# Q and K of chunks 2 and 3 made ahead of step 0, and the weight sums begun one step later

## The chip, the cores and the metric

The kernel runs on the 8 cores of one Trainium2 chip. Each core takes one of the 8 sequences of the batch and needs nothing from the others. The time is that of the slowest core, in device microseconds, as the median of several runs.

## The reference

One layer: a linear attention of higher order with a residual and a layer norm, and then a gated FFN with quantized weights and activations, again with residual and layer norm. Cut to what is computed:

```python
# attention, per head, over the 4096 positions t of a sequence
G    = G + k_t * (k_t @ C_QV)          # outer product
S_K  = S_K + k_t k_t^T
C_QV = C_QV + q_t v_t^T
o_t  = q_t @ (S_K @ C_QV - G)
x = layernorm(x + concat(o) @ W_o)

# FFN
wq(w)   = clip(round(w / mean|w|), -1, 1) * mean|w|        # weights: three values
aq(x)   = round to 8 bits by the row's max|x|
bitlinear(x, w) = aq(x) @ wq(w)^T
y = layernorm(x + bitlinear(silu(bitlinear(x, w_gate)) * bitlinear(x, w_up), w_down))
```

There are 16 heads of 64, a hidden size of 1024 and an inner size of 4096. `mean|w|` is taken over a whole weight matrix, so all of the FFN weights have to be read once (the sums) before any of them can be quantized.

## The kernel before

The sequence is cut into 32 chunks of 128 positions (`NC` = 32). The program of each engine is written out by hand, with semaphores between them. Attention is a loop `for i in range(-2, NC)` that is the same on every engine, and a step `i` works on several chunks at a time: on TensorE (`tensor`, line 577) it makes, in this order, the U scores of chunk i, the projection Q of chunk i+2 (`proj_T`, 64 matmuls), the B scores of chunk i+1, the projection K of chunk i+2 (64 matmuls), the output O of chunk i, x2 and the projection V of chunk i+1 (16 matmuls of 512 columns), the two states, the transposes, and the product with W_o of chunk i (`wo`). Steps -2 and -1 fill this pipeline: `q_chunks(-2)` gives chunks 0 and 1, and K0 and K1 are made in steps -2 and -1.

ScalarE (`scalar`) copies the results of each of these from PSUM to SBUF, in the order of the step. VectorE (`vector`) multiplies the U and the B scores with a mask (`masked`, four operations each), adds the residual of chunk i-1, takes its statistics and normalises it. A result in PSUM lies in one of six banks that are given out in turn (`bank_table`).

Q of chunk c is kept in `qT[c % 3]`, K in `kT[c % 2]`, and the inputs come as `xTb`, two chunks in one tile, of which there are two.

Into the same steps go the sums over the FFN weights: 48 blocks of 1 MB, block k in step i where `sums_at(i)` has it. Odd blocks are summed by ScalarE, even ones by VectorE. ScalarE does the first of its sums in a step early (`pump(i, True)`, between the copies of Q and of K) and the rest at the end of the step (`pump(i, False)`); VectorE does its at the end of a step. The blocks lie in six places of the tiles `wgs` and `wus`, which are otherwise empty until step 14; the upper part of `wus` is not used by them.

GpSimd's queue issues the loads of the weights, of `xTb` and of the blocks, one after the other: a load of a block waits until the sum that frees its place is done, and everything behind it on that queue waits too. A load of `xTb` waits until V of the chunks in that place is made. The SP queue loads x for the residual and stores the result of attention.

From step 13 on the FFN weights are read again and quantized, and from the end of attention the FFN runs, whose order the change doesn't touch.

Of the kernel before, what the change touches and what calls it, by code (L numbers as in the profile page):

```python
# [9 lines left out]
BF16 = mybir.dt.bfloat16  # L10
# [14 lines left out]
NC = 32  # L25
# [31 lines left out]

def sums_at(i):

    lo, hi = (min(max(k, 0), 14) * 48 // 14 for k in (i, i + 1))  # L60
    return range(lo, hi)


# [15 lines left out]

def q_chunks(i):  # L80

    return [0, 1] if i == -2 else [] if i == -1 else [i + 2] if i + 2 < NC else []


def bank_table():

    banks = {}

    def use(kind, c, n):
        if 0 <= c < NC:  # L90
            for k in range(n):
                banks[kind, c, k] = len(banks) % 6

    for i in range(-2, NC):
        use("U", i, 4)
        if i == 14:
            use("sum", 0, 1)
        for c in q_chunks(i):
            use("Q", c, 2)
        use("B", i + 1, 4)  # L100
        use("K", i + 2, 2)
        if i >= NC - 2:
            use("G", 2 * (i - NC + 2), 1)
            use("P", 2 * (i - NC + 2), 1)
        use("O", i, 2)
        if i >= NC - 2:
            use("G", 2 * (i - NC + 2) + 1, 1)
            use("P", 2 * (i - NC + 2) + 1, 1)
        use("X", i + 1, 2)
        use("V", i + 1, 2)  # L110
        use("xT", i + 1, 1)
        use("kt", i + 2, 1)
        use("W", i, 2)
    return banks
# [7 lines left out]
def build_program():  # L122
# [6 lines left out]
    wv_d = nc.dram_tensor("wv", [D, D], F32, kind="ExternalInput").ap()  # L129
# [15 lines left out]
    with ExitStack() as st:  # L145
# [5 lines left out]
        def sems(name, n):  # L151
# [292 lines left out]
        def gpsimd(eng):  # L444
# [92 lines left out]

            xT_load(0)
            w_load(d_wq, wq_sb, wq_d)
            w_load(d_wk, wk_sb, wk_d)  # L540
            w_load(d_wv, wv_sb, wv_d, (0,))
            xT_load(1)
            w_load(d_wv, wv_sb, wv_d, (1,))
            for i in range(-2, NC + 1):
                if i % 2 == 1 and (i + 3) // 2 < 16 and i > 0:
                    xT_load((i + 3) // 2)
# [30 lines left out]
        def tensor(eng):  # L577
# [41 lines left out]
            def k_T(c):  # L619

                b = take("kt", c, 0).ap().bitcast(BF16)
                e.wait_ge(s_K, 2 * c + 2)
                for p in range(8):
                    mm = eng.transpose(b[:, p * 128:(p + 1) * 128],
                                       kT[c % 2][:, p * 128:(p + 1) * 128], ident[:])
                mm.then_inc(t_kt, 1)
                give("kt", c, 0, s_kt, c + 1)

# [9 lines left out]
            def scores(kind, c, lhs, done, out_sem):  # L638

                for r in range(2):  # L640
                    be, bo = take(kind, c, 2 * r), take(kind, c, 2 * r + 1)
                    for pp in range(4):
                        p = 4 * r + pp
                        sl = slice(p * 128, (p + 1) * 128)
                        for j, b in ((0, be), (1, bo)):
                            ro = slice(64 * j, 64 * j + 64)
                            mm = eng.matmul(b[:, pp * 128:(pp + 1) * 128], lhs[ro, sl],  # L647
                                            qT[c % 3][ro, sl], start=True, stop=True)
                            if pp == 3:
                                mm.then_inc(done, 1)  # L650
                    give(kind, c, 2 * r, out_sem, 4 * c + 2 * r + 1)
                    give(kind, c, 2 * r + 1, out_sem, 4 * c + 2 * r + 2)

            def x2(c):

                for r in range(2):
                    b = take("X", c, r)
                    e.wait_ge(v_B, 4 * c + 2 * r + 2)
                    e.wait_ge(s_kt, c + 1)
                    e.wait_ge(s_S, 2 * c)  # L660
                    for pp in range(4):
                        p = 4 * r + pp
                        sl = slice(p * 128, (p + 1) * 128)
                        eng.matmul(b[:, pp * 128:(pp + 1) * 128], qT[c % 3][:, sl], skb[:, sl],
                                   start=(pp == 0), stop=False)
                        for j in range(2):
                            bo = (2 * r + j) * 512 + pp * 128
                            ho = p * 128 + 64 * j
                            mm = eng.matmul(b[:, pp * 128 + 64 * j:pp * 128 + 64 * j + 64],
                                            bts[:, bo:bo + 128], kc[:, ho:ho + 64],  # L670
                                            start=False, stop=(pp == 3 and j == 1))
                    mm.then_inc(t_X, 1)
                    give("X", c, r, s_X, 2 * c + r + 1)

            def o_T(c):

                for r in range(2):
                    b = take("O", c, r)
                    e.wait_ge(s_D, 2 * c)
                    for pp in range(4):  # L680
                        sl = slice((4 * r + pp) * 128, (4 * r + pp + 1) * 128)
                        eng.matmul(b[:, pp * 128:(pp + 1) * 128], db[:, sl], qT[c % 3][:, sl],
                                   start=(pp == 0), stop=(pp == 3), skip_group_check=True)
                    e.wait_ge(v_U, 4 * c + 2 * r + 2)
                    e.wait_ge(s_V, 2 * c + 2)
                    for pp in range(4):
                        for j in range(2):
                            bo = (2 * r + j) * 512 + pp * 128
                            ho = (4 * r + pp) * 128 + 64 * j
                            mm = eng.matmul(b[64 * j:64 * j + 64, pp * 128:(pp + 1) * 128],  # L690
                                            vc[c % 2][:, ho:ho + 64], uts[:, bo:bo + 128],
                                            start=False, stop=(pp == 3), skip_group_check=True)
                    mm.then_inc(t_O, 1)
                    give("O", c, r, s_O, 2 * c + r + 1)
# [159 lines left out]
            for i in range(-2, NC):  # L854
                cur, nxt, far = i >= 0, 0 <= i + 1 < NC, i + 2 < NC
                if cur:
                    e.wait_ge(s_XT, i + 1)
                    scores("U", i, x2T, t_U, v_U)
                if i == 14:
                    e.wait_ge(v_sc, 1)  # L860
                    eng.matmul(take("sum", 0, 0)[:, 0:3], ones[:], p0sum[:], start=True, stop=True
                               ).then_inc(t_sum, 1)
                    give("sum", 0, 0, v_sc, 2)
                for c in q_chunks(i):
                    proj_T("Q", c, wq_sb, d_wq, t_Q, s_Q)
                if nxt:
                    e.wait_ge(s_Q, 2 * i + 4)
                    e.wait_ge(s_K, 2 * i + 4)
                    scores("B", i + 1, kT[(i + 1) % 2], t_B, v_B)
                if far:  # L870
                    proj_T("K", i + 2, wk_sb, d_wk, t_K, s_K)
                if i >= NC - 2:
                    gate_up_0(0, 2 * (i - NC + 2))
                if cur:
                    o_T(i)
                if i >= NC - 2:
                    gate_up_0(0, 2 * (i - NC + 2) + 1)
                if nxt:
                    x2(i + 1)
                    v_proj(i + 1)  # L880
                if cur and nxt:
                    e.wait_ge(s_D, 2 * i)
                    state(i, pD, x2s[i % 2], vc[i % 2], t_D)
                if nxt and i + 1 < NC - 1:
                    e.wait_ge(s_S, 2 * (i + 1))
                    state(i + 1, pS, kc, kc, t_S)
                if nxt:
                    x2_T(i + 1)
                if far:
                    k_T(i + 2)  # L890
                if cur:
                    wo(i)
# [413 lines left out]
        def scalar(eng):  # L1306
# [100 lines left out]
            for i in range(-2, NC):  # L1407
                cur, nxt, far = i >= 0, 0 <= i + 1 < NC, i + 2 < NC
                for c in q_chunks(i):

                    e.wait_ge(t_O, 2 * i)
                    copies("Q", c, qT[c % 3], t_Q, s_Q)
                if i != NC - 2:
                    pump(i, True)
                if far:
                    e.wait_ge(t_B, 4 * (i + 1))
                    e.wait_ge(t_kt, i + 1)
                    copies("K", i + 2, kT[i % 2], t_K, s_K)
                if i >= NC - 2:
                    silu0(0, 2 * (i - NC + 2))  # L1420
                if cur:
# [18 lines left out]
                if far:  # L1440
                    e.wait_ge(t_X, 2 * (i + 2))
                    e.wait_ge(t_S, i + 2)
                    copy_T("kt", i + 2, kc, t_kt, s_kt)
                if i == NC - 2:
                    pump(i, True)
                pump(i, False)

# [78 lines left out]
```

## Time and profile before

| | us |
|---|---|
| median of 3 runs | 2034.79 |
| lowest, highest | 2031.06, 2038.64 |
| profiled execution | 2039.7 |
| its span on the slowest core (5) | 2038.1 |
| spans of the eight cores | 2017.0 to 2038.1 |
| TensorE busy | 1896.5 (93%) |
| VectorE busy | 1217.5 (60%) |
| ScalarE busy | 944.8 (46%) |
| GpSimd busy | 367.6 (18%) |
| mean granted clock of TensorE | 0.978 |

The profile is of one execution, and its times count from the first instruction of the core. The span is from the first to the last instruction; 1.6 us of the execution's time lie outside of it. TensorE is busy nearly throughout, but the first 100 us are the poorest stretch: of each 20 us TensorE was busy for 0.00, 12.48, 10.88, 13.04 and 12.40 us, and for all of the next 20.

### The profile page before, as it was taken

How to read it: one execution, taken by the hardware profiler on the slowest of the kernel's cores; microseconds unless marked ns; L12 is line 12 of the kernel's file. 1: busy time of each engine (PE TensorE's matmuls, PEld its weight loads, DVE VectorE, ACT ScalarE, POOL GpSimd, SP SyncE). 2: the span in 40 equal slices, each digit the busy share in tenths (PEclk: the TensorE clock that was granted, in tenths of full speed). 3: DMA queues.
4: the chain of work that ended last, by engine and by line, in shares of the span. 5: the costliest groups of instructions: out<-in, count | busy, mean ns of one | idle time of the engine just before them, and what ended most of it. 6: DMA issues, size and time to landing. Idle time of an engine off the chain costs nothing.

```text
span 2038.1 us, 40475 instructions; the slowest of 8 cores (2017.0 to 2038.1 us)
## 1 busy us (share of the span) xinstructions
PE 1896.5 (93%) x14882; PEld 1025.8 (50%) x14882; DVE 1217.5 (60%) x1836; ACT 944.8 (46%) x1261; POOL 367.6 (18%) x444
## 2 busy tenths in 40 slices
PE   3699999899998787999999999999999999999997
PEld 3477777677776433444444444444444444444443
DVE  0265665777876648876556556556556556555553
ACT  1366667576765532335334434434434444344340
POOL 2011111122221127401111102102112112111110
PEclk9899999999998888999999999999999999999999
DMA  9989797577767624263562662652753653644636
GB/s 145 246 220 259 228 263 227 156 207 226 224 204 209 201 77 124 47 155 92 146 145 88 161 141 77 175 124 84 159 137 93 161 125 103 155 115 123 145 81 178
DMA packets 263264, 317.37 MB, mean 156 GB/s; under 512 B 176928, under 2 KB 205728, under 8 KB 258976
## 3 DMA queue, kind: packets, MB, share of 16 engines
q1 hardware_dynamic: 215328, 197.34, 36.9%
q0 software_dynamic: 47744, 117.45, 22.6%
q8 instruction: 123, 2.02, 0.4%
q14 instruction: 69, 0.57, 0.1%
HBM read 251.82 MB, written 37.75 MB: 142 GB/s over the span
## 4 chain that ended last, share of the span: by engine, by line
PE 85%; DMA 6%; DVE 4%; issue 3%; another core or an unknown queue 1%; ACT 1%; POOL 0%; SPq 0%; DVEq 0%; POOLq 0%; ACTq 0%
PE pb L779 24%; PE pb L842 16%; PE pb L600 10%; PE pS L779 7%; PE pb L613 5%; PE pb L714 4%; PE pb L724 3%; PE pD L842 3%; PE pS L842 3%; PE pD L779 2%; DMA wk_sb<-wk 2%; PE pb L647 1%; DMA w_hbm<-p0w 1%; DMA s1x<-s_hbm 1%
## 5 line engine op out<-in xcount | busy, mean ns | idle before, releaser
L842 PE MATMUL pb<-ring,hqT 128*128 128x512 fp8e4 x1536 | 418.6, 379 | 4.1 <-DVE ht L1061 4.1
L842 PEld LDWEIGHTS pb<-ring,hqT 128*128 128x128 f16 x1536 | 149.8, 98 | 189.3 <-issue 10.6
L779 PE MATMUL pb<-wgs,xA 128*128 128x512 fp8e4 x896 | 229.7, 378 | 7.6 <-DVE ht L1061 0.9
L536 POOL TENSOR_TENSOR ht<-ht,hq 128x512 f32<-128x512 f32 x112 | 141.6, 1265 | 499.9 <-ACT hq L1382 499.9
L1403 ACT ACTIVATE ht<-ht,cons,qm 128x1024 f32<-128x1024 f32 x128 | 148.5, 1231 | 96.0 <-DVE qm L1116 89.6
L1061 DVE TENSOR_TENSOR ht<-pb,ht 128x512 f32<-128x512 f32 x128 | 88.5, 692 | 154.9 <-ACT ht L1363 101.0
L779 PE MATMUL pb<-wus,xS 128*128 128x512 fp8e4 x672 | 172.5, 379 | 0.0
L600 PE MATMUL pb<-xTb,wq_sb 128*128 128x128 bf16 x2048 | 131.7, 230 | 43.6 <-DMA wq_sb<-wq 25.7
L1363 ACT ACTIVATE ht<-pb,cons,xsc 128x512 f32<-128x512 f32 x128 | 99.5, 777 | 150.9 <-PE pb L779 102.7
L1124 DVE TENSOR_SCALAR hq<-ht 128x1024 f16<-128x1024 f32 x128 | 95.0, 748 | 107.7 <-DMA hqT<-hq 77.4
L1096 DVE TENSOR_REDUCE amp<-ht 128x1 f32<-128x1024 f32 x128 | 154.9, 1210 | 1.8
L600 PEld LDWEIGHTS pb<-xTb,wq_sb 128*128 128x128 bf16 x2048 | 126.5, 104 | 47.2 <-issue 45.1
L779 PEld LDWEIGHTS pb<-wgs,xA 128*128 128x128 f16 x896 | 81.6, 97 | 132.8 <-issue 46.6
L613 PE MATMUL pb<-wv_sb,xTb 128*128 128x512 bf16 x512 | 120.4, 390 | 24.5 <-ACT kT L1336 15.9
L600 PE MATMUL pb<-xTb,wk_sb 128*128 128x128 bf16 x2048 | 123.4, 222 | 9.2 <-DMA wk_sb<-wk 4.7
L600 PEld LDWEIGHTS pb<-xTb,wk_sb 128*128 128x128 bf16 x2048 | 117.6, 99 | 13.0 <-issue 9.9
L714 PE MATMUL pb<-wo_sb,oT 128*128 128x512 bf16 x512 | 115.7, 379 | 0.0
L779 PE MATMUL pb<-wT,xA 128*128 128x512 fp8e4 x448 | 115.0, 379 | 0.7
L779 PE MATMUL pS<-wT,xA 128*128 128x512 fp8e4 x448 | 114.9, 379 | 0.7
L978 DVE TENSOR_TENSOR bts<-pb,trium_sb 128x512 bf16<-128x512 f32 x128 | 79.5, 684 | 54.1 <-PE pb L647 54.1
L1390 ACT COPY pb<-pb 128x512 f32<-128x512 f32 x56 | 31.9, 570 | 171.5 <-PE pb L779 171.5
L1390 ACT COPY pS<-pb 128x512 f32<-128x512 f32 x56 | 31.9, 570 | 170.1 <-PE pb L779 170.1
(145 smaller groups left out, 3037.4 us busy)
## 6 DMA issues: line engine op xcount, KB each, us to landing
ring<-w_hbm SPq DMA_DIRECT2D x128, 512.0 KB, 4.7
x_c<-x SPq DMA_DIRECT2D x32, 512.0 KB, 6.9
s_hbm<-x_c SPq DMA_DIRECT2D x32, 512.0 KB, 6.0
p0in<-wg POOLq DMA_DIRECT2D x32, 512.0 KB, 6.9
p0in<-wu POOLq DMA_DIRECT2D x32, 512.0 KB, 6.4
p0in<-wd POOLq DMA_DIRECT2D x32, 512.0 KB, 5.2
s1x<-s_hbm SPq DMA_DIRECT2D x32, 512.0 KB, 3.6
r2t<-s_hbm SPq DMA_DIRECT2D x32, 512.0 KB, 5.1
```

The lines of the kernel that those rows point to most:

```text
L536: eng.tensor_tensor(hsl, hsl, gsc[p % 2], ALU.mult).then_inc(p_m1, 1)
L600: mm = eng.matmul(b[:, pp * 128:(pp + 1) * 128], w_sb[:, ic * D + p * 128:ic * D + (p + 1) * 128], xTb[c // 2 % 2][:, ic * 256 + xo:ic * 2 ...
L613: mm = eng.matmul(b[:], xTb[c // 2 % 2][:, ic * 256 + xo:ic * 256 + xo + 128], wv_sb[:, ic * D + r * 512:ic * D + r * 512 + 512], start=(i ...
L714: mm = eng.matmul(b[:], oT[:, p * 128:(p + 1) * 128], wo_sb[:, p * D + r * 512:p * D + r * 512 + 512], start=(p == 0), stop=(p == 7))
L779: mm = eng.matmul(bank[:], xo[:, x0 + ic * 128:x0 + (ic + 1) * 128], wsb[:, w0 + ic * step:w0 + ic * step + 512], start=first and ic == 0, ...
L842: mm = eng.matmul(bk[r][:], hqT[k][:, kt * 128:(kt + 1) * 128], ring[l % 4][:, wo_:wo_ + 512], start=(kt == 0), stop=(kt == 31))
L978: eng.tensor_tensor(dst[:, g * 512:(g + 1) * 512], pb[BANK[kind, c, g]][:], trium[:], ALU.mult).then_inc(out_sem, 1)
L1061: eng.tensor_tensor(hsl, up[:], hsl, ALU.mult).then_inc(v_m0, 1)
L1096: eng.reduce_max(amp[:, 4 * k + j:4 * k + j + 1], ht[k][:, j * 1024:(j + 1) * 1024], axis=AX.X, apply_absolute_value=True).then_inc(v_am, 1)
L1124: eng.tensor_scalar(hq[g % 4][:], ht[k][:, j * 1024:(j + 1) * 1024], -MAGIC, None, ALU.add).then_inc(v_q2, 1)
L1363: eng.activation(ht[0][:, p * 512:(p + 1) * 512], gate[:], AF.Silu, bias=CZERO, scale=xsc[:, 2 * (c % 4):2 * (c % 4) + 1]).then_inc(s_g0, 1)
L1403: eng.activation(hsl, hsl, AF.Identity, bias=CMAGIC, scale=qm[:, k:k + 1]).then_inc(s_q1, 1)
```

## The change

Q of chunks 2 and 3 is made in step -2 and K of chunks 2 and 3 in step -1; steps 0 and 1 then have neither. Their copies of Q3, K2 and K3 lie in the part of `wus` that the blocks don't use. The load of `xTb` for chunks 2 and 3 is issued ahead of wk and not between the two halves of wv. The 48 sums are spread over steps 1 to 13, not 0 to 13, and in steps 1 and 2 both of ScalarE's come at the end of the step.

```diff
 def sums_at(i):
-    lo, hi = (min(max(k, 0), 14) * 48 // 14 for k in (i, i + 1))
+    lo, hi = (min(max(k - 1, 0), 13) * 48 // 13 for k in (i, i + 1))
     return range(lo, hi)
...
 def q_chunks(i):
-    return [0, 1] if i == -2 else [] if i == -1 else [i + 2] if i + 2 < NC else []
+    return [0, 1, 2, 3] if i == -2 else [i + 2] if 2 <= i < NC - 2 else []
+
+
+def k_chunks(i):
+
+    return [0] if i == -2 else [1, 2, 3] if i == -1 else [i + 2] if 2 <= i < NC - 2 else []
...
+        q_c = [qT[c % 3] for c in range(NC)]
+        k_c = [kT[c % 2] for c in range(NC)]
+        q_c[3], k_c[2], k_c[3] = (wus.ap().bitcast(BF16)[:, 8192 + 1024 * b:9216 + 1024 * b]
+                                  for b in range(3))
...
             xT_load(0)
             w_load(d_wq, wq_sb, wq_d)
+            xT_load(1)
             w_load(d_wk, wk_sb, wk_d)
-            w_load(d_wv, wv_sb, wv_d, (0,))
-            xT_load(1)
-            w_load(d_wv, wv_sb, wv_d, (1,))
+            w_load(d_wv, wv_sb, wv_d)
...
-                if far:
-                    proj_T("K", i + 2, wk_sb, d_wk, t_K, s_K)
+                for c in k_chunks(i):
+                    proj_T("K", c, wk_sb, d_wk, t_K, s_K)
...
-                if i != NC - 2:
+                if 2 < i != NC - 2:
                     pump(i, True)
-                if far:
-                    e.wait_ge(t_B, 4 * (i + 1))
-                    e.wait_ge(t_kt, i + 1)
-                    copies("K", i + 2, kT[i % 2], t_K, s_K)
+                for c in k_chunks(i):
+                    if i >= 0:
+                        e.wait_ge(t_B, 4 * (c - 1))
+                        e.wait_ge(t_kt, c - 1)
+                    copies("K", c, k_c[c], t_K, s_K)
...
-                if i == NC - 2:
+                if i <= 2 or i == NC - 2:
                     pump(i, True)
                 pump(i, False)
```

How this moves instructions, at three places. In the rows, `wq_sb` marks a projection Q and `wk_sb` a projection K, `bts` and `uts` the masked B and U scores, and `pb` a bank of PSUM.

On GpSimd, from the first load to the loads of step 2, before (`wgs<-wg` and `wus<-wg` are loads of blocks):

```order
L460 DMA xTb0<-xT 128x8x256
L451 DMA wq_sb<-wq 128x8x512 x2
L451 DMA wk_sb<-wk 128x8x512 x2
L451 DMA wv_sb<-wv 128x8x512
L460 DMA xTb1<-xT 128x8x256
L451 DMA wv_sb<-wv 128x8x512
L451 DMA wo_sb<-wo 128x8x512 x2
L471 DMA wgs<-wg 128x2048 x4
L471 DMA wus<-wg 128x2048 x2
L471 DMA wgs<-wg 128x2048 x2
L460 DMA xTb0<-xT 128x8x256
```

and now, up to the load of `xTb` for chunks 6 and 7:

```order
L461 DMA wq_sb<-wq 128x8x512 x2
L470 DMA xTb1<-xT 128x8x256
L461 DMA wk_sb<-wk 128x8x512 x2
L461 DMA wv_sb<-wv 128x8x512 x2
...
L481 DMA wgs<-wg 128x2048 x4
L481 DMA wus<-wg 128x2048
L470 DMA xTb0<-xT 128x8x256
...
L481 DMA wgs<-wg 128x2048 x2
L481 DMA wus<-wg 128x2048 x2
L470 DMA xTb1<-xT 128x8x256
```

The load of `xTb1` has moved ahead of wk, that of `xTb0` for chunks 4 and 5 ahead of the loads of blocks 5 to 7, and the next one stands behind the loads of blocks 8 to 11.

On TensorE, in steps -2 and -1, before:

```order
L600 MATMUL pb<-xTb,wq_sb 128x128 x128
L600 MATMUL pb<-xTb,wk_sb 128x128 x64
L624 MATMUL pb<-ident_sb,kT 128x128 x8
L647 MATMUL pb<-qT,kT 128x128 x16
L600 MATMUL pb<-xTb,wk_sb 128x128 x64
```

and now:

```order
L609 MATMUL pb<-xTb,wq_sb 128x128 x256
L609 MATMUL pb<-xTb,wk_sb 128x128 x64
L633 MATMUL pb<-ident_sb,kT 128x128 x8
L656 MATMUL pb<-qT,kT 128x128 x16
L609 MATMUL pb<-xTb,wk_sb 128x128 x192
```

Two projections Q and two projections K more stand ahead of V of chunk 0.

On ScalarE, from the end of step -1 to the copies of step 1, before (line 1311 is a weight sum):

```order
L1341 COPY x2T<-pb 128x1024
L1341 COPY kc<-pb 128x1024
L1336 CAST qT<-pb 128x512 x2
L1311 ACTIVATE wgs,p0acc<-wgs,cons 128x2048
L1336 CAST kT<-pb 128x512 x2
L1336 CAST oT<-pb 128x512 x2
L1336 CAST x2s<-pb 128x512 x2
```

and now, from the end of step -1 and then from the end of step 1 to the end of step 2 (line 1320 is a weight sum):

```order
L1350 COPY kc<-pb 128x1024
L1345 CAST oT<-pb 128x512 x2
L1345 CAST x2s<-pb 128x512 x2
...
L1350 COPY kc<-pb 128x1024
L1320 ACTIVATE wgs,p0acc<-wgs,cons 128x2048
L1345 CAST qT<-pb 128x512 x2
L1345 CAST kT<-pb 128x512 x2
...
L1350 COPY kc<-pb 128x1024
L1320 ACTIVATE wgs,p0acc<-wgs,cons 128x2048
L1320 ACTIVATE wus,p0acc<-wus,cons 128x2048
```

Step 0 has no sum any more, step 1 has one at its end, and step 2 has both of its sums behind all its copies.

## Rows read from the trace of the kernel before

**Rows 1.** The page: the chain that ended last, by engine.

```profile
PE 85%; DMA 6%; DVE 4%; issue 3%; another core or an unknown queue 1%; ACT 1%; POOL 0%; SPq 0%; DVEq 0%; POOLq 0%; ACTq 0%
```

**Rows 2.** Timeline of TensorE, core 5: start us, us, operation [idle before <-releaser].

```profile
36.66 1.95 PE L600 MATMUL pb<-xTb,wk_sb 128*128 128x128 bf16 x32 [0.40 <-DMA wk_sb<-wk]
42.93 3.40 PE L600 MATMUL pb<-xTb,wk_sb 128*128 128x128 bf16 x32 [4.33 <-DMA wk_sb<-wk]
...
48.24 3.75 PE L600 MATMUL pb<-xTb,wk_sb 128*128 128x128 bf16 x64
...
52.74 1.89 PE L613 MATMUL pb<-wv_sb,xTb 128*128 128x512 bf16 x8
63.31 3.44 PE L613 MATMUL pb<-wv_sb,xTb 128*128 128x512 bf16 x8 [8.68 <-DMA wv_sb<-wv]
...
69.69 0.63 PE L647 MATMUL pb<-qT,x2T 64*128 64x128 bf16 x16 [1.57 <-ACT x2T L1341]
...
77.30 3.17 PE L600 MATMUL pb<-xTb,wk_sb 128*128 128x128 bf16 x54 [2.08 <-issue]
...
90.34 5.31 PE L613 MATMUL pb<-wv_sb,xTb 128*128 128x512 bf16 x16 [7.60 <-ACT kT L1336]
...
97.11 3.62 PE L714 MATMUL pb<-wo_sb,oT 128*128 128x512 bf16 x16
...
119.91 0.62 PE L647 MATMUL pb<-qT,x2T 64*128 64x128 bf16 x16
```

**Rows 3.** Timeline of ScalarE, core 5: the sums of blocks 1 and 5.

```profile
87.63 2.00 ACT L1311 ACTIVATE wgs<-wgs,cons 128x2048 f32<-128x2048 f32 x1 [12.95 <-DMA wgs<-wg]
...
119.71 2.02 ACT L1311 ACTIVATE wus<-wus,cons 128x2048 f32<-128x2048 f32 x1
```

**Rows 4.** Timeline of VectorE, core 5: masks in steps 0 and 1, statistics between.

```profile
70.18 2.48 DVE L978 TENSOR_TENSOR uts<-pb,trium_sb 128x512 bf16<-128x512 f32 x4 [19.50 <-PE pb L647]
...
101.44 2.48 DVE L978 TENSOR_TENSOR uts<-pb,trium_sb 128x512 bf16<-128x512 f32 x4
103.83 1.28 DVE L993 BATCH_NORM_STATS2 bn<-x_c 128x6 f32<-128x512 f32 x2
...
105.39 2.48 DVE L978 TENSOR_TENSOR bts<-pb,trium_sb 128x512 bf16<-128x512 f32 x4
```

**Rows 5.** Timeline of GpSimd, core 5: when loads were issued.

```profile
6.18 0.92 POOL L451 DMA_DIRECT2D wv_sb<-wv  x1
7.04 0.93 POOL L460 DMA_DIRECT2D xTb<-xT  x1
...
12.62 1.15 POOL L471 DMA_DIRECT2D wus<-wg  x2
...
96.20 0.89 POOL L460 DMA_DIRECT2D xTb<-xT  x1 [5.40 <-PE pb L613]
...
134.72 0.91 POOL L460 DMA_DIRECT2D xTb<-xT  x1 [1.34 <-PE pb L613]
```

**Rows 6.** Issue to landing (last number, us) of these five, in that order.

```profile
wv_sb<-wv POOLq DMA_DIRECT2D x1, 1024.0 KB, 42.1
xTb<-xT POOLq DMA_DIRECT2D x1, 512.0 KB, 50.0
wus<-wg POOLq DMA_DIRECT2D x1, 1024.0 KB, 83.8
xTb<-xT POOLq DMA_DIRECT2D x1, 512.0 KB, 11.0
xTb<-xT POOLq DMA_DIRECT2D x1, 512.0 KB, 18.4
```

**Rows 7.** Busy time of each engine in a stretch; PEclk is the granted clock.

```profile
core 5: us, PE busy (x) PEld busy (x) DVE busy (x) ACT busy (x) POOL busy (x), PEclk, DMA share, GB/s
40.00:45.00 5.00, 2.07 (x20) 2.10 (x21) 0.00 (x0) 0.00 (x0) 0.00 (x0) 0.76 1.02 131
```

**Rows 8.** Waits of VectorE in 560 to 780 us: total us, times, longest.

```profile
DVE p0w L947 <- DMA w_hbm<-p0w: 22.4, 7, 4.9
```

More of the change, by code:

```diff
@@ L100, in bank_table @@
         use("B", i + 1, 4)
-        use("K", i + 2, 2)
+        for c in k_chunks(i):
+            use("K", c, 2)
         if i >= NC - 2:
@@ L624, in k_T @@
                     mm = eng.transpose(b[:, p * 128:(p + 1) * 128],
-                                       kT[c % 2][:, p * 128:(p + 1) * 128], ident[:])
+                                       k_c[c][:, p * 128:(p + 1) * 128], ident[:])
                 mm.then_inc(t_kt, 1)
@@ L647, in scores @@
                             mm = eng.matmul(b[:, pp * 128:(pp + 1) * 128], lhs[ro, sl],
-                                            qT[c % 3][ro, sl], start=True, stop=True)
+                                            q_c[c][ro, sl], start=True, stop=True)
                             if pp == 3:
@@ L663, in x2 @@
                         sl = slice(p * 128, (p + 1) * 128)
-                        eng.matmul(b[:, pp * 128:(pp + 1) * 128], qT[c % 3][:, sl], skb[:, sl],
+                        eng.matmul(b[:, pp * 128:(pp + 1) * 128], q_c[c][:, sl], skb[:, sl],
                                    start=(pp == 0), stop=False)
@@ L681, in o_T @@
                         sl = slice((4 * r + pp) * 128, (4 * r + pp + 1) * 128)
-                        eng.matmul(b[:, pp * 128:(pp + 1) * 128], db[:, sl], qT[c % 3][:, sl],
+                        eng.matmul(b[:, pp * 128:(pp + 1) * 128], db[:, sl], q_c[c][:, sl],
                                    start=(pp == 0), stop=(pp == 3), skip_group_check=True)
@@ L868, in tensor @@
                     e.wait_ge(s_K, 2 * i + 4)
-                    scores("B", i + 1, kT[(i + 1) % 2], t_B, v_B)
-                if far:
-                    proj_T("K", i + 2, wk_sb, d_wk, t_K, s_K)
+                    scores("B", i + 1, k_c[i + 1], t_B, v_B)
+                for c in k_chunks(i):
+                    proj_T("K", c, wk_sb, d_wk, t_K, s_K)
                 if i >= NC - 2:
@@ L1411, in scalar @@
                     e.wait_ge(t_O, 2 * i)
-                    copies("Q", c, qT[c % 3], t_Q, s_Q)
-                if i != NC - 2:
+                    copies("Q", c, q_c[c], t_Q, s_Q)
+                if 2 < i != NC - 2:
                     pump(i, True)
-                if far:
-                    e.wait_ge(t_B, 4 * (i + 1))
-                    e.wait_ge(t_kt, i + 1)
-                    copies("K", i + 2, kT[i % 2], t_K, s_K)
+                for c in k_chunks(i):
+                    if i >= 0:
+                        e.wait_ge(t_B, 4 * (c - 1))
+                        e.wait_ge(t_kt, c - 1)
+                    copies("K", c, k_c[c], t_K, s_K)
                 if i >= NC - 2:
```

## The prediction

> **What bounds the kernel now.** I read the page first. Its chain of work that ended last lies to 85% on TensorE and to 6% on DMA [rows 1], so time is mostly TensorE's own work, and a change of order can only win where TensorE waits. I then read TensorE's timeline of the first 120 us on core 5, the slowest core. It shows three pieces. Up to 63.3 us TensorE follows the weights: it waits 4.3 us for the second half of wk and 8.7 us for the second half of wv, which it gets at 63.3 us [rows 2]. Step 0 starts with the U scores at 69.7 us and ends where wo(0) ends, at 100.7 us; it takes 31.0 us and has a wait of 7.6 us for ScalarE in front of V1 and one of 2.1 us for "issue" inside K2 [rows 2]. Step 1 runs from there to 119.9 us: 19.2 us, the pitch of a step in which TensorE never waits [rows 2]. ScalarE's row tells why step 0 waited: it stood 12.95 us at the sum of block 1 of the FFN weights, whose load landed at 87.6 us, and the copies of K2, O0 and X1 are queued behind that sum [rows 3].
>
> So the places to cost are: the time to the first U scores, the 31.0 us of step 0, step 1, and what the early steps then ask of the DMA queue. Later steps have the same TensorE work before and after.
>
> **Up to the first U scores: a loss.** The GpSimd queue is served in order. The landings are 6.18 + 42.1 = 48.3 us for the first half of wv, 7.04 + 50.0 = 57.0 us for xT of chunks 2 and 3, and 63.3 us for the second half of wv [rows 2, 5, 6]. From the second half of wk at 42.9 us to 63.3 us, 20.4 us passed for two weight halves and this xT. A weight half takes 6.3 us (36.7 to 42.9 us, for wk [rows 2]), which leaves 7.8 us for xT; its own slot reads 8.7 us (57.0 - 48.3). I take 7.8 us, the value that adds up. The change puts xT in front of wk, so wk's halves land at 44.5 and 50.7 us, and wv's second half stays at 63.3 us, since the bytes ahead of it are the same.
>
> TensorE fills the time before 50.7 us with Q2 and Q3 (128 matmuls, 7.4 us) and the first half of K0; xT lands 6.3 us before 44.5 us, so all of this ends by 38.2 + 7.4 + 1.95 = 47.6 us. These 7.4 us are free, hidden by the wk load. The second half of K0 then runs from 50.7 us, in 3.40 us as before, when it also followed a wait of 4 us [rows 2]: 54.1 us. K1 follows 1.9 us later (48.24 against 46.33 [rows 2]): 56.0 us. Now come K1, K2, K3, 3.7 us each, where before only K1 stood: 67.1 us. x2(0) takes 0.75 us (51.99 to 52.74), V0 two halves of 1.8 us (16 matmuls of this size take 3.6 us in wo), and the U scores start 2.9 us after V0's end, as at 66.75 to 69.69 us [rows 2]. That is 74.4 us, against 69.7 us: **4.7 us lost**. K1 to K3 cover the wait for wv altogether, and overrun it.
>
> **Step 0: the gain.** Without Q2 and K2, and with no weight sum on either ScalarE or VectorE, VectorE's masks pace it. They start 0.5 us after the U scores do; four U masks take 2.5 us and four B masks 2.5 us [rows 4], 5.5 us in all. O(0) lies beside the B masks. The second half of x2(1) takes 0.4 us more, V1 3.6 us, and from V1's end to wo's end it is 5.0 us as before (95.65 to 100.7 us [rows 2]). Step 0 comes to 14.5 us in place of 31.0 us: **16.5 us gained**. wo(0) starts at about 86 us; the wo load, queued ahead of the sums, is in before the sum that landed at 87.6 us and its predecessor, so it does not hold.
>
> **Step 1.** It loses Q3 and K3, 7.4 us of TensorE time, but VectorE is what is late next. Its U masks begin 0.8 us after the step does (101.44 us) and end at 3.2 us; the statistics take 1.5 us (103.83 to 105.39), and the four B masks end at 7.2 us [rows 4]. Then come 0.4 for x2, 3.6 for V2 and 5.0 to the end: 16.2 us against 19.2 us, **3.0 us gained**, so more than half of the 7.4 us turns into waits for masks.
>
> **What the moved sums and loads cost.** Sums 0 to 2 go from step 0 to step 1 and sit at the end of both queues, where their data is long in. On GpSimd, xT of chunks 4 and 5 was issued at 96.20 us behind the load of sum 7, and is now issued at V1's end; it stands behind the load of sum 4, which lands at 12.62 + 83.8 = 96.4 us [rows 5, 6]. With 7.8 us it is in at 104.2 us, and Q4 wants it at 74.4 + 14.5 + 16.2 + 0.6 = 105.7 us, later still with the term below. This is free by 1.5 us or more.
>
> xT of chunks 6 and 7 is less well covered. It now stands on GpSimd behind the load of sum 11, which waits for ScalarE's sum 5, and in step 2 both of ScalarE's sums are late. A late sum starts 19.0 us into a step (119.71 - 100.7) and each takes 2.2 us with its readout [rows 3]; the second is done at 23.4 us, and xT is issued at about 24.0 us from the start of step 2. Q6 wants it at 2 x 19.2 + 0.6 = 39.0 us, 15.0 us later. The same tile, issued at 134.72 us behind three sum loads, took 18.4 us; the one at 96.20 us took 11.0 us [rows 5, 6]. The ends are 0 and 3.4 us; I take 2.0 us, nearer to the 18.4, since three sum loads are ahead here too: **2.0 us lost**. What is queued behind this wait is all of TensorE.
>
> The "issue" wait of 2.1 us in K2 [rows 2] is inside the 31.0 us. It came after some 460 matmuls, and the program now reaches that number inside K1 to K3, again on a stretch without other waits. I charge it again, **2.1 us lost**, with 0 and 4.2 us as the ends. The other sums are 3.7 a step rather than 3.4; ScalarE and VectorE have steps with two each in both versions, so this I cost at nothing; the cover is their idle time in a step that TensorE bounds.
>
> TensorE's clock is a bound too. The granted clock was 0.76 of full speed in 40 to 45 us, after a wait of 4.3 us [rows 7], and V1 took 5.31 us at 90.34 us after 7.6 us of waiting, where 3.6 us is usual [rows 2]. The waits for masks in steps 0 and 1 are of 1 to 2 us, like those around 69.7 us, after which K and Q ran at their full pace. I take 0 and keep 2 x 1.7 = 3.4 us as the end.
>
> Sum: -4.7 + 16.5 + 3.0 - 2.0 - 2.1 = **10.7 us gained**. The profiled execution has 2039.7 us, 1.6 us of it outside core 5's span of 2038.1 us, and would become 2029.0 us. It lies 4.9 us over the median of three runs, 2034.8 us, so the forecast for the median is 2024.1 us. Its own range: the xT slot from 6.3 to 8.7 us (+1.5, -0.9), "issue" (+2.1, -2.1), xT of chunk 6 (+2.0, -1.4), clock (-3.4), so a gain of 2.9 to 16.3 us: 2018.5 to 2031.9 us.
>
> **Rivals.**
>
> *xT costs its bytes only.* It reads 1 MB where a weight half reads 2 MB. For it: from sum 4's landing at 96.4 us to that of xT at 96.20 + 11.0 = 107.2 us there were three sum loads and this xT; sums 1 to 4 landed 2.9 us apart (87.6 to 96.4), so three take 8.8 us and leave about 2.1 us [rows 3, 5, 6]. Against it: the 7.8 us among the very loads that the change reorders. With 3.1 us the second half of wk lands at 46.0 us and K1 starts at 49.9 us; K3 ends at 61.0 us, x2 at 61.8 us, V0 at 65.4 us, the scores start at 68.3 us, 6.1 us earlier than in my sum. Gain 16.8 us: 2018.0 us. The Trainium skill's page "DMA: Bandwidth & Descriptors" (Specifications) says that transfers of 512 B or more already go at line rate, which is this rival; the slot among the first loads disagrees, the later one agrees.
>
> *The losses fall together.* xT of chunk 6 late by 3.4 us, V1 and V2 at the lower clock, one more "issue" wait: 10.7 - 1.4 - 3.4 - 2.1 = 3.8 us, 2031.0 us. Each has its row; that they all come is the weak point.
>
> *Slower: the clock stays down from wk to V0.* The second half of K0 starts after a wait at the lower of the clock's two levels (1.2 and 2.4 GHz). If TensorE stayed there for K1 to K3 and V0, six halves would take 3.40 and not 1.95 us (8.7 us) and V0 twice 1.55 us more (3.44 against 1.89 [rows 2]): 11.8 us, 1.1 us more than the gain, 2035.9 us. It decides from about 10.7 us, that is, if nearly the whole stretch is slow. Against it: after the same wait, K1 ran in 3.75 us at full pace. The Trainium skill's page "TensorE: Matmul & The Clock Gate" (HAM oscillation) tells of kernels whose work between waits is too short to keep the clock up; here 11 us of dense work follow, so the row speaks against it.
>
> *The gain is given back at the end of attention.* There VectorE waits 22.4 us for the stores of quantized weights [rows 8]. If something there keeps a time of its own, the gain is absorbed: 2034.8 us. Against it: every load, store and quantization there is started by an earlier unit of the same core, and so moves with it.
>
> **Numbers.** Forecast 0.50, bytes only 0.17, losses together 0.23, slower 0.04, given back 0.06. A bound of 0.5%, about what a measurement of this kernel can tell from no change, is 10.2 us, or 2024.6 us; the forecast lies on it, so I split its 0.50 as 0.31 above and 0.19 within. Faster by over 0.5%: 0.31 + 0.17 = 0.48. Within: 0.19 + 0.23 + 0.06, less a little for noise = 0.47. Slower by over 0.5%: 0.05, the clock case and what I have not seen. The range is 2014 to 2032 us: its lower end leaves room below the bytes case for an "issue" wait that stays away and a Q6 that does not wait, its upper end takes in the losses together, and leaves out the last two cases and the tails.
>
> **What would show it.** In TensorE's timeline of the changed kernel: the second half of wk at about 50.7 us (46.0 if bytes decide), no wait for wv, U scores of step 0 at 74 to 77 us, a step 0 of 14.5 us with no wait for ScalarE longer than 2 us, a step 1 of 16 us with its waits on the masks, and the U scores of step 2 near 107 us. Behind that the pitch must be 19.2 us, with one wait for xTb at Q6 of 0 to 3.4 us. Wrong would be a wait of TensorE for wo or for xT before Q4, step 0 near 20 us, or a stage of quantization that is longer than before by about the gain.

## The result, and the profile after

| | before | changed |
|---|---|---|
| median, us | 2035.72 | 2031.38 |
| runs | 20 | 20 |
| ratio to before, 95% interval | | 0.9975 [0.9965, 0.9985] |
| profiled execution, us | 2039.7 | 2024.96 |
| spans of its eight cores, us | 2017.0 to 2038.1 | 2013.3 to 2023.2 |
| mean of the eight spans, us | 2026.8 | 2018.1 |
| mean granted clock of TensorE | 0.978 | 0.980 |

Some executions have cores with a lower granted clock throughout and take some per cent longer; the ratio and all comparisons of spans leave these out, the medians here don't. The kernel became faster by 4.3 us by the medians, 5.1 us by the ratio. The forecast was 10.7 us. 2031.4 us lies inside the range, at its upper end, where "the losses fall together" had 2031.0 us.

The two profiled executions are 14.7 us apart, three times what the medians are. The one of before lay 4.0 us over its median, the one of after 6.4 us under. Their slowest cores can't be compared, and so I also took means over the eight cores, below.

The chain of work that ended last looks as before [rows 1]:

```profile
PE 84%; DMA 6%; DVE 4%; issue 3%; ACT 1%; POOL 0%; DVEq 0%; SPq 0%; POOLq 0%; ACTq 0%
```

The timeline of TensorE says more. Here it is for core 3, the slowest of the changed kernel (start us, us, operation, the idle time before it and its releaser). Line 609 is the projections Q and K, 622 is V, 656 the scores, 723 the product with W_o; before, they were 600, 613, 647 and 714.

```profile
47.29 3.11 PE L609 MATMUL pb<-xTb,wk_sb 128*128 128x128 bf16 x32 [3.60 <-DMA wk_sb<-wk]
...
53.13 11.60 PE L609 MATMUL pb<-xTb,wk_sb 128*128 128x128 bf16 x192
...
65.48 3.62 PE L622 MATMUL pb<-wv_sb,xTb 128*128 128x512 bf16 x16
...
72.04 0.63 PE L656 MATMUL pb<-qT,x2T 64*128 64x128 bf16 x16 [1.57 <-ACT x2T L1350]
...
78.38 3.70 PE L622 MATMUL pb<-wv_sb,xTb 128*128 128x512 bf16 x16
...
83.54 3.62 PE L723 MATMUL pb<-wo_sb,oT 128*128 128x512 bf16 x16
87.08 0.62 PE L656 MATMUL pb<-qT,x2T 64*128 64x128 bf16 x16
...
95.27 5.47 PE L622 MATMUL pb<-wv_sb,xTb 128*128 128x512 bf16 x16
...
102.20 3.62 PE L723 MATMUL pb<-wo_sb,oT 128*128 128x512 bf16 x16
105.75 0.62 PE L656 MATMUL pb<-qT,x2T 64*128 64x128 bf16 x16
106.31 3.75 PE L609 MATMUL pb<-xTb,wq_sb 128*128 128x128 bf16 x64
...
150.74 5.10 PE L609 MATMUL pb<-xTb,wq_sb 128*128 128x128 bf16 x64 [5.86 <-DMA xTb<-xT]
```

Against [rows 2]: the wait of 8.68 us for the second half of wv is gone, K1 to K3 run in one piece (11.60 us for 192 matmuls), V1 follows at full pace, and step 0 lasts from 72.04 to 87.08 us, 15.0 us where it was 31.0. Step 1 lasts 18.7 us, and its V2 runs at 5.47 us where 3.62 us is usual. And there is something new far behind: at 144.9 us TensorE stops for 5.86 us, for xT of chunks 6 and 7.

The same on all cores. Each number is the start of wo(i) on TensorE, which closes step i, as a mean over the eight cores of a profiled execution:

| us | wo(0) | wo(1) | wo(3) | wo(4) | wo(12) | wo(31) | span |
|---|---|---|---|---|---|---|---|
| before | 96.5 | 115.8 | 154.2 | 173.5 | 329.3 | 740.2 | 2026.8 |
| changed | 83.2 | 101.1 | 139.6 | 165.4 | 321.9 | 731.8 | 2018.1 |
| changed, run again (e5) | 83.0 | 100.8 | 139.3 | 165.0 | 323.7 | 735.0 | 2021.2 |

Up to wo(3) the change is worth 14.6 to 14.9 us, more than the 12.7 us that the terms ahead of xT add up to. In step 4 alone, from wo(3) to wo(4), 6.5 us go again. Another 0.7 to 2.9 us go up to wo(12). From wo(31) on nothing changes: 1286.6, 1286.3 and 1286.2 us to the end.

Step 4 is where the gain went, so I read its cause backwards. The load of xT is the work of GpSimd's queue. Core 3 (line 481 is the load of a block, 470 that of xT):

```profile
82.63 0.90 POOL L470 DMA_DIRECT2D xTb<-xT  x1 [69.39 <-PE pb L622]
...
127.47 0.53 POOL L481 DMA_DIRECT2D wgs<-wg  x1 [15.12 <-ACT wgs L1320]
127.98 0.53 POOL L481 DMA_DIRECT2D wus<-wg  x1
129.44 0.53 POOL L481 DMA_DIRECT2D wus<-wg  x1 [0.93 <-PE pb L609]
130.07 0.91 POOL L470 DMA_DIRECT2D xTb<-xT  x1
131.93 0.63 POOL L481 DMA_DIRECT2D wgs<-wg  x1
```

The queue stood for 15.12 us at the load of block 9, which waits for ScalarE's sum 3. This is one of the two sums that the change has put at the end of step 2, as ScalarE's timeline shows:

```profile
124.80 2.02 ACT L1320 ACTIVATE wgs<-wgs,cons 128x2048 f32<-128x2048 f32 x1
126.80 2.00 ACT L1320 ACTIVATE wus<-wus,cons 128x2048 f32<-128x2048 f32 x1
```

Then three block loads, xT and one more block load leave within 4.5 us. This is what the issues of xT at 82.63 and at 130.07 us took to land (last number, us), in that order:

```profile
xTb<-xT POOLq DMA_DIRECT2D x1, 512.0 KB, 12.7
xTb<-xT POOLq DMA_DIRECT2D x1, 512.0 KB, 20.4
```

And this is what the DMA engines did meanwhile (busy time of each engine, PEclk the granted clock, then DMA share and GB/s):

```profile
core 3: us, PE busy (x) PEld busy (x) DVE busy (x) ACT busy (x) POOL busy (x), PEclk, DMA share, GB/s
...
95.00:100.00 5.00, 5.00 (x21) 2.04 (x19) 4.41 (x3) 1.21 (x3) 0.53 (x1) 0.60 0.79 260
...
120.00:130.00 10.00, 10.00 (x164) 7.57 (x165) 5.33 (x10) 9.78 (x14) 1.57 (x3) 1.00 0.25 65
...
130.00:140.00 10.00, 10.00 (x164) 7.49 (x162) 5.52 (x7) 6.48 (x11) 3.37 (x6) 1.00 0.94 292
...
151.00:156.00 5.00, 5.00 (x72) 4.90 (x71) 0.00 (x0) 0.65 (x2) 0.00 (x0) 0.74 1.00 329
```

For 10 us they had little to do (share 0.25), because the queue stood; then everything came at once (0.94). xT landed at 150.5 us; TensorE wanted it at 144.9 us. The first window is most of V2, at a granted clock of 0.60, so mostly at the lower of the clock's two levels (1.2 and 2.4 GHz), the last one Q6 behind its wait, at 0.74: its 64 matmuls took 5.10 us, against 3.75 us for Q4. The cores differ in this. TensorE's wait for this xT was 1.7 us on core 6 and 8.7 us on core 1, 5.1 us on average, and Q6 behind it lasted 3.7 to 6.6 us, 5.1 us on average. The 5.1 us of waiting and the 1.4 us by which Q6 was longer than 3.75 us add up to the 6.5 us of step 4.

The wait of VectorE for the stores of quantized weights, [rows 8] with 22.4 us, is the same after (VectorE's waits, 560 to 780 us):

```profile
DVE p0w L956 <- DMA w_hbm<-p0w: 22.8, 7, 4.9
```

### The profile page after: what moved, and what is told of

The parts are those of the page before. It is cut to its first block, busy times and chain, and to the rows that moved or that the text cites. A ratio compares the mean times of both kernels' runs of the same rounds, so it can differ in the third digit from the quotient of the medians.

```text
span 2023.2 us, 40472 instructions; the slowest of 8 cores (2013.3 to 2023.2 us)
## 1 busy us (share of the span) xinstructions
PE 1894.3 (94%) x14882; PEld 1023.2 (51%) x14882; DVE 1218.0 (60%) x1836; ACT 945.7 (47%) x1261; POOL 370.2 (18%) x444
## 4 chain that ended last, share of the span: by engine, by line
PE 84%; DMA 6%; DVE 4%; issue 3%; ACT 1%; POOL 0%; DVEq 0%; SPq 0%; POOLq 0%; ACTq 0%
PE pb L788 25%; PE pb L851 16%; PE pb L609 9%; PE pS L788 7%; PE pb L622 4%; PE pb L733 4%; PE pb L723 4%; PE pS L851 3%; PE pD L851 3%; PE pD L788 2%; DMA wk_sb<-wk 2%; PE pb L656 1%; DMA w_hbm<-p0w 1%; DMA xTb<-xT 1%; PE pb L699 1%
## 5 line engine op out<-in xcount | busy, mean ns | idle before, releaser
L609 PE MATMUL pb<-xTb,wq_sb 128*128 128x128 bf16 x2048 | 127.6, 226 | 49.0 <-DMA wq_sb<-wq 24.3
L1372 ACT ACTIVATE ht<-pb,cons,xsc 128x512 f32<-128x512 f32 x128 | 99.5, 777 | 150.5 <-PE pb L788 102.1
L609 PEld LDWEIGHTS pb<-xTb,wq_sb 128*128 128x128 bf16 x2048 | 122.7, 102 | 52.5 <-issue 50.7
```

Source lines behind the costliest of these rows:

```text
L609: mm = eng.matmul(b[:, pp * 128:(pp + 1) * 128], w_sb[:, ic * D + p * 128:ic * D + (p + 1) * 128], xTb[c // 2 % 2][:, ic * 256 + xo:ic * 2 ...
L1372: eng.activation(ht[0][:, p * 512:(p + 1) * 512], gate[:], AF.Silu, bias=CZERO, scale=xsc[:, 2 * (c % 4):2 * (c % 4) + 1]).then_inc(s_g0, 1)
```

## The experiments

My theory: the gain of the first steps is real and stays, and a large part of it is lost in step 4, since the load of xT stands in GpSimd's queue behind loads that wait for ScalarE's late sums. The rivals: the DMA engines are simply full there, so that any order ends at the same time; the changed Q and K collide with something later; the gain is lost over the later steps, not in step 4.

Each row is against the kernel before on the same chip: e1 to e4 together, e5, e2b, e6 and e7 together, and e8 to e10 together. "Executions" is how many of the variant were compared, and "cores" is the change of the mean of the eight cores' spans over them, which shows what the slowest core alone blurs. Rows with few executions, e2b above all, weigh less. The edits stand in the sections below.

| | executions | ratio, 95% interval | us by the ratio | cores, us |
|---|---|---|---|---|
| e1, xT ahead of blocks 9 to 11 | 8 | 0.9943 [0.9924, 0.9962] | -11.6 | -12.6 |
| e2, first sum of step 2 early | 4 | 0.9931 [0.9905, 0.9958] | -14.0 | -13.5 |
| e3, sums part alone | 8 | 0.9996 [0.9978, 1.0014] | -0.8 | -2.9 |
| e4, Q and K part alone | 12 | 0.9981 [0.9966, 0.9995] | -3.9 | -2.6 |
| e5, the changed kernel again | 11 | 0.9986 [0.9974, 0.9998] | -2.9 | -5.3 |
| e2b, e2 again | 2 | no interval, 2022.5 and 2022.9 us | | -11.8 |
| e6, e2 and V ahead of O in steps 0, 1 | 4 | 0.9922 [0.9906, 0.9937] | -15.9 | -16.1 |
| e7, xT still later | 8 | 0.9987 [0.9975, 0.9999] | -2.7 | -3.0 |
| e8, e3 with e2's sums | 9 | 0.9970 [0.9951, 0.9989] | -6.1 | -8.0 |
| e9, e6 again | 6 | 0.9923 [0.9900, 0.9947] | -15.7 | -16.7 |
| e10, e2 again | 11 | 0.9944 [0.9925, 0.9963] | -11.4 | -13.1 |

### e1: xT of chunks 6 and 7 ahead of the load of block 9

```diff
                 for k in sums_at(i):
                     sum_load(k + NPS - 1)
+                    if k == 3:
+                        xT_load(3)
...
-                if i % 2 == 1 and (i + 3) // 2 < 16 and i > 0:
+                if i % 2 == 1 and (i + 3) // 2 < 16 and i > 0 and i != 3:
                     xT_load((i + 3) // 2)
```

> The changed kernel with one load moved: xT of chunks 6 and 7 is issued in step 2 behind the load of block 8, no longer behind the loads of blocks 9 to 11 (and so behind ScalarE's late sum 5). Theory (its place in GpSimd's queue is what costs): step 4 goes from 25.8 us in the mean of the cores back to 19.3 us, no wait for xTb, and the time falls by 6 to 9 us from the changed kernel's 2031.4 us, to 2022 to 2025 us, a ratio to the kernel before near 0.994. Rival (the DMA engines are full there, whatever the order): the wait for xTb stays above 4 us on some cores or moves to the sums, and the time stays within 3 us of 2031 us. Rival (a later stage keeps a time of its own): the wait is gone, step 4 is 19.3 us, and the time is still 2029 to 2032 us.

GpSimd's queue on core 3, its slowest: xT leaves ahead of the load that waits for the sum, as soon as V3 has freed its place.

```profile
123.67 0.91 POOL L470 DMA_DIRECT2D xTb<-xT  x1 [8.23 <-PE pb L624]
130.57 0.55 POOL L481 DMA_DIRECT2D wgs<-wg  x1 [5.99 <-ACT wgs L1322]
```

It lands after 7.5 us in place of 20.4. TensorE's Q6 has no wait and its full pace (TensorE's timeline, same core):

```profile
147.93 3.75 PE L611 MATMUL pb<-xTb,wq_sb 128*128 128x128 bf16 x64
```

Step 4 is 19.3 us on average, the pitch of a step without waits, and the ratio falls from 0.9975 and 0.9986 for the changed kernel to 0.9943. One load, moved by three places, brings 6 to 9 us. The same bytes were still loaded, so the DMA engines were not too full; the order was wrong.

### e2, e2b, e10: ScalarE's first sum of step 2 early again

```diff
-                if 2 < i != NC - 2:
+                if 1 < i != NC - 2:
                     pump(i, True)
...
-                if i <= 2 or i == NC - 2:
+                if i <= 1 or i == NC - 2:
                     pump(i, True)
```

> The changed kernel with ScalarE's first sum of step 2 put back between the copies of Q and K; one late sum is left in step 2 in place of two. Theory of the queue: xT of chunks 6 and 7 is issued about 2 us sooner and has one load less (block 9 goes out early) in the burst ahead of it, so the wait in step 4 falls by 2 to 5 us from its mean of 5.1 us, and the time to about 2027 us. Rival (full DMA engines): the step 4 wait stays as it is, 2031 us.

> The changed kernel with ScalarE's first sum of step 2 between the copies of Q and K, once more, since its first measurement rests on few runs. Theory of the queue: 0.993 to 0.994, step 4 at 19.3 us, 6 to 9 us faster than the changed kernel beside it. Rival (the first figure was luck): within 3 us of the changed kernel.

> The changed kernel with ScalarE's first sum of step 2 early, on the same chip as the other two: 0.993 to 0.994, that is 3 to 4 us under the sums' part alone, which is what Q and K made early add once the queue is free.

I had expected only a part of the wait to go, since xT still stands behind the load that needs the second, late sum. The queue on core 5, the slowest of e2:

```profile
113.66 0.58 POOL L481 DMA_DIRECT2D wgs<-wg  x1 [0.94 <-ACT wgs L1320]
...
127.84 0.53 POOL L481 DMA_DIRECT2D wus<-wg  x1 [10.43 <-ACT wus L1320]
128.47 0.91 POOL L470 DMA_DIRECT2D xTb<-xT  x1
```

Two of the three blocks now leave some 11 to 14 us ahead of the third, and only one is left to leave with xT. The DMA share in 120 to 130 us is 0.90, where it was 0.25 on core 3 of the changed kernel. xT lands at 144.4 us, 0.8 us before Q6 wants it at 145.2 us. Step 4 is 19.3 to 19.9 us, as a mean over the cores, in the three profiles, with no wait for xT on any core, and the time falls to 0.9931 and 0.9944. Against e5, the changed kernel measured together with it, e2b is 6.5 us faster by the mean of the spans, on two executions. So the whole of the loss in step 4 hangs on when two sums are done, and half of the cure was enough, by a margin of under 1 us on this core.

### e3 and e8: the sums part alone

e3 is the kernel before with the change's `sums_at` and both sums of ScalarE late in the steps up to 2; Q and K stay where they were. e8 is e3 with the conditions of e2.

> The kernel before with the sums' part alone: sums in steps 1 to 13 and late in steps 1 and 2; Q and K and the order of the loads as before. Theory: ScalarE no longer stops step 0, which falls from 31.0 us to 21.4 us (the pitch and the 2.1 us of issue), a gain of 9.6 us; xT of chunks 6 and 7 is issued as late against its use as in the changed kernel, so about 6 us are lost in step 4: 2032 us. Rival (the wait in step 4 comes from the loads piling up in a shorter time, that is from Q and K made early): no wait in step 4, 2026 us.

> The sums' part alone, as two runs ago, but with ScalarE's first sum of step 2 between the copies of Q and K: only steps 0 and 1 are then without an early sum. Theory of the queue: the 6.5 us of step 4 go, the 10.4 us of step 0 stay, ratio near 0.995 (10 us), so that this small part of the change is worth two thirds of what the whole can give. Rival (step 4's wait in that run had to do with step 0 coming early): step 4 stays near 25 us.

By the slowest core e3 can't be told from before, 0.9996; by the mean of the spans it is 2.9 us faster. I had expected some 4 us. TensorE of e3, core 5:

```profile
72.43 0.63 PE L647 MATMUL pb<-qT,x2T 64*128 64x128 bf16 x16 [1.30 <-ACT x2T L1341]
...
93.61 0.62 PE L647 MATMUL pb<-qT,x2T 64*128 64x128 bf16 x16
```

Step 0 is 21.2 us in place of 31.0, and wo(3) is 10.4 us earlier on average. But TensorE's waits in 130 to 190 us on that core have

```profile
PE pb L600 <- DMA xTb<-xT: 7.5, 1, 7.5
```

and step 4 lasts 25.8 us on average over the cores, as in the changed kernel. That leaves 3.9 us of the 10.4 us at wo(4). So the loss in step 4 comes with the sums alone and does not need Q and K. In e8, with the early sum, no core waits for xT, and step 4 is 20.2 us; what is left over the pitch is waits for "issue", above all on core 2. The gain is 6.1 us by the ratio (0.9970) and 8.0 us by the cores, less than the 10 us that I had expected.

### e4: the Q and K part alone

The changed kernel with the old `sums_at` and the old two conditions.

> The changed kernel with the sums as in the kernel before (steps 0 to 13, ScalarE's first one early): Q and K and the order of the loads alone. Theory: in step 0 ScalarE again waits for block 1 until about 88 us with the copies of O behind it, so V1 starts near 91 us as before and nearly all of the gain of step 0 is gone; step 1 still gives 2 to 3 us, step 4 has little or no wait for xTb: 2032 to 2034 us. Rival (Q and K made early are worth their 14.8 us by themselves): 2021 to 2025 us.

ScalarE of e4, core 5, and then TensorE on the same core:

```profile
89.67 2.00 ACT L1320 ACTIVATE wgs<-wgs,cons 128x2048 f32<-128x2048 f32 x1 [16.32 <-DMA wgs<-wg]
```

```profile
78.54 3.62 PE L622 MATMUL pb<-wv_sb,xTb 128*128 128x512 bf16 x16
...
93.84 1.01 PE L642 MATMUL pb<-ident_sb,x2s 128*128 128x128 bf16 x8 [11.05 <-ACT x2s L1345]
95.50 5.76 PE L723 MATMUL pb<-wo_sb,oT 128*128 128x512 bf16 x16
101.19 0.62 PE L656 MATMUL pb<-qT,x2T 64*128 64x128 bf16 x16
...
109.37 5.64 PE L622 MATMUL pb<-wv_sb,xTb 128*128 128x512 bf16 x16
...
120.02 0.62 PE L656 MATMUL pb<-qT,x2T 64*128 64x128 bf16 x16
```

The sum of block 1 still holds ScalarE until its data is in. I had expected V1 near 91 us. It starts at 78.5 us, and the transposes behind it wait instead: TensorE waits 11.05 us for the copies of x2, where it waited for those of K2 before. Making Q and K earlier gives TensorE less to do in step 0, and nearly all of it turns into waiting: wo(0) is only 1.7 us earlier. Of the 2 to 3 us that I expected in step 1 about 1 us came: from its U scores to those of step 2 it lasts 18.3 us on average and 18.8 us on this core, where V2 took 5.64 us, at the lower clock. wo(0), slow behind the wait (5.76 us), takes even that back, so that from wo(0) to wo(1) it is 19.2 us as before. Where the sum does not stand in the way, the same Q and K are worth about 5 us (e10 against e8 on one chip: 13.1 against 8.0 us of gain).

### e5 and e7: the changed kernel again, and xT still later

e7 is e1 with `k == 7` in place of `k == 3`: xT leaves behind the load of block 12, one place further back than in the changed kernel.

> The changed kernel as it is, on one chip with the three that follow. Every theory expects its 0.9975 again, with a wait for xTb in step 4 that differs from core to core (2 to 9 us); it is the measure for the others.

> The changed kernel with xT of chunks 6 and 7 one place further back in GpSimd's queue, behind the load of block 12, which waits for VectorE's normalisation of step 3. Theory of the queue: it is issued some 2 to 3 us later and behind one load more, so step 4 grows from 25.8 us by 3 to 6 us and the time to 2035 us or more. Rival (full DMA engines, or the landing is set by something that is not the place in the queue): step 4 stays at 25 to 27 us.

Of e7's profiled execution cores 4 to 7 are read, whose mean granted clock was 0.98. TensorE's waits there in 100 to 200 us:

```profile
PE pb L611 <- DMA xTb<-xT: 5.6, 1, 5.6
...
PE pb L611 <- DMA xTb<-xT: 12.6, 1, 12.6
...
PE pb L611 <- DMA xTb<-xT: 5.1, 1, 5.1
```

Those are cores 4, 5 and 7, where the changed kernel had 8.4, 4.5 and 6.8 us; core 6 went from 1.7 to 11.3 us. On average the wait went from 5.4 to 8.7 us, though it was shorter on two of the four. Step 4 is 30.3 us on these cores, against 26.0 us on the same four in the changed kernel. The growth of 4 us is in the 3 to 6 us that I had expected. For the whole kernel I had expected 2035 us or more: by the mean of the spans e7 is 2.3 us slower than e5, by the ratio the two cannot be told apart. On average the wait grows with the delay, as the queue theory says, but this rests on four cores of one execution; how much of it reaches the end of the kernel this pair does not settle.

### e6 and e9: V ahead of O in steps 0 and 1

In steps 0 and 1 TensorE waits for the masks of U and B, and behind the waits of step 1 it runs V2 partly at the lower clock. e6 has the edit of e2, and on top of it `v_proj(i + 1)` moved into these waits; ScalarE's copies and `bank_table` follow it.

```diff
                 for c in k_chunks(i):
                     proj_T("K", c, wk_sb, d_wk, t_K, s_K)
+                if i in (0, 1):
+                    v_proj(i + 1)
...
                     x2(i + 1)
-                    v_proj(i + 1)
+                    if i not in (0, 1):
+                        v_proj(i + 1)
```

> The kernel of the run before, and V of chunk i+1 made ahead of O of chunk i in steps 0 and 1 (on ScalarE its copies too), to fill TensorE's wait for VectorE's masks. Theory (these two steps are paced by the masks, 1.3 us of them in step 0 and more in step 1, with V behind them): step 0 falls by about 2.4 us and step 1 from 17.5 to about 15 us, so 4 to 5 us in all: ratio near 0.991. Rival (something else, ScalarE's copies or the clock, takes their place): under 1 us.

> The changed kernel with ScalarE's sum early in step 2 and V ahead of O in steps 0 and 1, once more, for more runs: 0.991 to 0.993, 4 to 5 us under the next one.

TensorE of e6, core 4:

```profile
73.69 0.63 PE L659 MATMUL pb<-qT,x2T 64*128 64x128 bf16 x16 [1.57 <-ACT x2T L1356]
...
76.21 3.61 PE L625 MATMUL pb<-wv_sb,xTb 128*128 128x512 bf16 x16 [0.20 <-DVE uts L993]
...
87.38 0.62 PE L659 MATMUL pb<-qT,x2T 64*128 64x128 bf16 x16
...
90.18 3.61 PE L625 MATMUL pb<-wv_sb,xTb 128*128 128x512 bf16 x16 [0.20 <-DVE uts L993]
...
101.35 0.62 PE L659 MATMUL pb<-qT,x2T 64*128 64x128 bf16 x16
```

Step 0 is 13.7 us, step 1 14.0 us, and V2 runs in 3.61 us. Step 0 became shorter by 0.9 us only, where I had expected 2.4 us, and step 1 by some 3.5 us, more than expected. In e9 step 0 is 14.5 us on average. Against e2 alone this is worth 4.3 us (e6 against e2b) and 3.6 us (e9 against e10) by the mean of the spans. The ratio is 0.9922 and 0.9923, the best of all versions here: some 16 us faster than before and 11 to 13 us faster than the change as it was made.

## Why the prediction was right or wrong

The prediction had the sign, the mechanism of the gain and the place of the loss behind it, but 10.7 us where 4.3 to 5.1 us were measured. Term by term, as means over the cores of the profiled executions:

- **Up to the first U scores, -4.7 us predicted: -3.3 us.** They start at 72.1 us on average, against 68.8 us before. The second half of wk landed at 48.4 us on average, not 50.7. The prediction had read core 5 alone, where this half came 1.3 us later than on average before; on that core it landed at 50.4 us. xT's slot, from the second half of wq to the start of Q2, was 6.5 to 9.4 us on the seven cores that show it, 7.8 on average as taken. K1 to K3 cover the wait for wv, as said. "xT costs its bytes only", the rival with 3.1 us, falls with this slot. The Trainium skill's page "DMA: Bandwidth & Descriptors" (Specifications) has transfers of 512 B or more at line rate. This slot does not agree with it, and the measured 7.8 us decide.
- **Step 0, +16.5 us predicted: +16.6 us.** It lasts 14.7 us on average (14.5 predicted) against 31.2 us. The masks pace it, in the order and with the times that the working gave.
- **Step 1, +3.0 us predicted: +1.4 us.** The waits for masks are there, and the B masks end 7.2 us into the step on core 3, as taken. V2 starts 8.2 us into it, where the working had 7.6. It then takes 3.8 to 5.8 us over the cores, 4.6 on average, against 3.6, so the clock cost 1.0 us here. I had taken this as the end of the range and 0 as the value, by the row of K and Q behind the waits around 69.7 us. e6 confirms it from the other side: with the waits filled, V2 takes 3.61 us and step 1 14.0 us. The Trainium skill's page "TensorE: Matmul & The Clock Gate" (HAM oscillation) has short runs of matmuls between waits for data that lose the clock. I had used it for K1 to V0 only, which kept their pace. The granted clock of 0.60 in V2 on core 3 agrees with it, though the waits here are for masks.
- **xT of chunks 4 and 5, nothing predicted: nothing.** On core 3 it was issued at 82.63 us and landed 12.7 us later, at 95.3, where the working had 104.2. Q4 began at 106.31 us without a wait.
- **"issue", -2.1 us predicted: 0 where I put it.** K1 to K3 ran without such a wait. Waits of this kind, mostly of 1 to 3 us, stand in steps 5 to 12 on most cores: 1.4 us a core before, 1.6 us in the changed kernel and some 3 us in e5. Up to wo(12) 0.7 to 2.9 us more are lost than the working has, in e5 mostly by them.
- **xT of chunks 6 and 7, -2.0 us predicted: -6.5 us. This is the step that failed.** "The ends are 0 and 3.4 us; I take 2.0 us, nearer to the 18.4, since three sum loads are ahead here too." The moment of issue was right: 24.3 us from the start of step 2 on core 3 (105.75 to 130.07), with 24.0 predicted, and so was the wait as such. Mis-sized was its price, 5.1 us of waiting and 1.4 us of a slower Q6. The landing took 16.3 to 23.2 us over the cores, 20.4 on core 3, while my end was the 18.4 us of a queue that had kept moving. I counted the loads ahead of xT but not that all of them would leave together with it, after 10 us at a DMA share of 0.25. To this came the lower clock of Q6, up to 2.8 us on a core, which I had not put behind this wait. And one price was charged for all cores, where step 4 takes 21.0 us on one core and 30.8 us on another. With -6.5 in its place the sum is 6.2 us, against the 5.3 us of mean gain in e5's runs. That it comes so close is partly luck: with every term as measured the sum is 8.1 us, which is what the profiles have at wo(4), and the rest goes in the steps behind it.

Of the rivals, "given back at the end of attention" is out: the stretch from wo(31) on is as long as before in each profile. The slower case is out: K1 to K3 took 10.9 to 11.7 us, where 3.75 us each are 11.3. "The losses fall together" had the number, but not the mechanism: of its three parts the clock cost 1.0 us in V2 and nothing in V1, xT cost 6.5 us in place of 3.4, and the "issue" wait did not come ahead of step 0, let alone twice.

The queue theory stands on e1 and e2, which touch only when this load and two sums come, and take the loss away, and on e3, which has the loss without Q and K. The rival of full DMA engines is out by e1, and that of a collision with Q and K by e3. What stays open is why V2 starts 0.6 us later in step 1 than the masks let it by my working, how a wait in step 4 carries through to the slowest core (e7), and the 0.7 to 2.9 us in steps 5 to 12, which vary from one execution to the next.

## What to carry to other kernels

When work is moved later, follow its completion to everything that is queued behind it: here a sum of 2 us, moved to the end of a step, held the queue for 15 us, and the load that mattered stood behind it though it had nothing to do with the sum. A load that a critical engine will want belongs ahead of the loads that wait for a consumer. And a landing time read from a queue that flows is no bound for a queue that stood and then lets everything go at once; price such a load together with all that will leave with it, for each core, and remember that the slowest one counts.

## What the runs showed of the hardware

- The same load of xT, for the same chunks, took 7.5 us to land when it left alone (e1, core 3), 15.9 us with one block load directly ahead (e2, core 5), and 20.4 us as part of the burst (changed kernel, core 3).
- With the same program and data of the same shape, cores differed by 7 us in one wait (1.7 to 8.7 us), and by 10 us in their spans.
- A wait of TensorE can cost more than its length. In the changed kernel 8.65 us of waiting on core 1 were followed by Q6 at 6.58 us in place of 3.75, while 2.19 us on core 2 left it at its full pace:

```profile
151.16 6.58 PE L609 MATMUL pb<-xTb,wq_sb 128*128 128x128 bf16 x64 [8.65 <-DMA xTb<-xT]
...
143.78 3.73 PE L609 MATMUL pb<-xTb,wq_sb 128*128 128x128 bf16 x64 [2.19 <-DMA xTb<-xT]
```
